# Giving every indirect DMA of a graph network kernel an index limit

### What is the reference?

```python
def reference(x, src, dst, edge_attr_3, edge_attr_32, edge_weight, ...):
    h = relu(layernorm(x))                      # layer 0: sums of edge attributes by src, then an MLP
    x = x + L0(h, edge_index, edge_attr_32, ...)        # segment_sum(edge_attr, src), batch norm, two matmuls
    h = relu(layernorm(x))                      # layer 1: messages from gathered rows
    x = x + L1(h, edge_weight, edge_attr_3, ...)        # Fj = features[src]; out.at[dst].add(msg)
    h = relu(layernorm(x))                      # layer 2: three rounds with edge weights
    x = x + L2(h, edge_index, edge_weight)              # segment_sum(norm * out[src], dst), clip
    h = relu(layernorm(x))                      # layer 3: three rounds without weights, batch norm
    return x + L3(h, edge_index, ...)                   # segment_sum(wn * z[src], dst), relu, batch norm
```

### Which lines change?

Two registers of GpSimd are set once: the last cell of `both` with its spare cells (10,240,511) and the last node row (3199). Every indirect DMA, add or gather, is given the one that fits its table as `bounds_check`: an index above the limit would be skipped and reported. No index of this kernel is above it, so the same bytes move to the same places. Nothing else is changed.

```diff
             pool.iota(spare[:, :], [[P, 4]], base=BIG, channel_multiplier=1,
                       allow_small_or_imprecise_dtypes=True).then_inc(s_const, 1)
 
+            last_entry = pool.to_reg(BIG + 4 * P - 1)
+            last_node = pool.to_reg(NP - 1)
+
             def add(first_c, n):
 
                 pool.wait_ge(s_idx, (first_c + n) // 2)
@@
                 for c in range(first_c, first_c + n):
                     pool.indirect_dma_start(both, bass.IndirectOffsetOnAxis(ap=sc_idx[:, c:c + 1], axis=0),
-                                            sc_val[:, c // 2, c % 2, :], None,
+                                            sc_val[:, c // 2, c % 2, :], None, bounds_check=last_entry,
                                             compute_op=ALU.add).then_inc(s_add, 16)
 
             def gather(s, ks):
@@
                 for k in ks:
                     pool.indirect_dma_start(gath[:, s % 2, k, :], None, feat_dram,
-                                            bass.IndirectOffsetOnAxis(ap=src_i[:, 4 * s + k:4 * s + k + 1], axis=0)).then_inc(s_gath[s % 2], 16)
+                                            bass.IndirectOffsetOnAxis(ap=src_i[:, 4 * s + k:4 * s + k + 1], axis=0),
+                                            bounds_check=last_node).then_inc(s_gath[s % 2], 16)
```

### Where does the old version spend its time?

The page is one execution under the profiler, slowest core; times in us unless marked ns, Lnnn a source line. Parts: engine busy times, 40 slices in busy tenths (PEclk is TensorE's granted clock), DMA queues, the critical chain, the costliest instruction groups (busy, mean ns, idle before and its releaser), DMA issues.

```text
span 3949.2 us, 69045 instructions
## 1 busy us (share of the span) xinstructions
PE 3232.9 (82%) x18235; PEld 2334.3 (59%) x18235; DVE 2873.3 (73%) x6330; ACT 2546.8 (64%) x3663; POOL 2122.2 (54%) x1582
## 2 busy tenths in 40 slices
PE   4778888888827899999999999999999554676776
PEld 3665555555516677887887788778877211222322
DVE  8889999999916789999999999999999211101111
ACT  5889999999825578888888888888887222200000
POOL 0016666666668788887888888878877000000000
PEclk8889999999957899999999999999999877787888
DMA  7982323332222222222222222223322899878665
GB/s 271 380 313 37 40 40 39 38 40 40 30 25 34 34 46 49 50 51 50 50 50 51 49 50 51 50 49 50 51 49 41 367 427 428 358 306 367 272 266 203
DMA packets 278978, 512.64 MB, mean 130 GB/s; under 512 B 151623, under 2 KB 201928, under 8 KB 261016
## 3 DMA queue, kind: packets, MB, share of 16 engines
q1 hardware_dynamic: 118120, 323.62, 22.7%
q0 software_dynamic: 137984, 39.44, 12.8%
q10 hardware_dynamic: 22832, 149.11, 9.1%
HBM read 360.07 MB, written 151.93 MB: 130 GB/s over the span
## 4 chain that ended last, share of the span: by engine, by line
DMA 27%; POOL 21%; PE 18%; issue 16%; DVE 15%; DVEq 2%; ACT 1%; ACTq 0%; another core or an unknown queue 0%; SPq 0%; POOLq 0%
POOL both L458 16%; DMA both<-kept 12%; PE ps L741 10%; PE ps L823 7%; POOL kept L467 5%; DMA adj_c<-kept 4%; DVE kept L1154 3%; DMA big<-adj_c 2%; DVE kept L1164 2%; DMA attr<-in_ea 2%; DMA big<-both 2%; DVE prod L1002 1%; DVE prod L1012 1%; PE ps L859 1%; DMA big<-adj_w 1%
## 5 line engine op out<-in xcount | busy, mean ns | idle before, releaser
L458 POOL DMA_INDIRECT both<-kept x784 | 1330.5, 1697 | 709.2 <-DMA both<-big 273.6
L741 PE MATMUL ps<-prod,big 128*128 128x170 f32 x7840 | 1210.8, 315 | 96.9 <-DVE prod L1002 96.7
L741 PEld LDWEIGHTS ps<-prod,big 128*128 128x128 f32 x7840 | 1160.5, 194 | 218.5 <-DVE prod L1002 212.0
L746 PE MATMUL ps<-prod,onehot 128*128 128x416 f32 x3136 | 812.2, 394 | 200.8 <-DVE prod L1012 156.0
L467 POOL DMA_INDIRECT kept<-feat_dram,kept x784 | 786.9, 1004 | 238.9 <-issue 127.7
L555 ACT ACTIVATE big<-iota_b,kept 128x256 f32<-128x256 f32 (+1 forms) x1568 | 914.5, 654 | 0.0
L1012 DVE SCALAR_TENSOR_TENSOR prod<-iota_a,kept,prod 128x832 fp32r<-128x832 f32 x784 | 806.0, 1080 | 48.7 <-DVE prod L1028 47.5
L746 PEld LDWEIGHTS ps<-prod,onehot 128*128 128x128 f32 x3136 | 568.4, 199 | 416.8 <-DVE prod L1012 368.2
L560 ACT ACTIVATE big<-big 128x2560 f32<-128x2560 f32 x196 | 458.0, 2337 | 359.9 <-PE ps L741 359.8
L795 PE MATMUL ps<-w2mix,kept 65*128 65x384 f32 x1568 | 564.0, 503 | 24.8 <-ACT kept L600 19.1
L1164 DVE TENSOR_REDUCE kept<-kept 128x80 f32<-128x1280 f32 x392 | 561.3, 1471 | 0.0
(11 more groups left out here) (171 smaller groups left out, 2483.5 us busy)
## 6 DMA issues: line engine op xcount, KB each, us to landing
both<-big ACTq DMA_DIRECT2D x40, 2000.0 KB, 8.2
big<-both SPq DMA_DIRECT2D x50, 1600.0 KB, 12.3
big<-adj_c SPq DMA_DIRECT2D x48, 1600.0 KB, 9.9
big<-adj_w SPq DMA_DIRECT2D x32, 1600.0 KB, 10.1
adj_c<-kept ACTq DMA_DIRECT2D x42, 800.0 KB, 36.3
adj_w<-kept ACTq DMA_DIRECT2D x32, 800.0 KB, 38.4
kept<-keys_dram SPq DMA_DIRECT2D x98, 256.0 KB, 3.2
kept<-keys_dram SPq DMA_DIRECT2D x196, 128.0 KB, 3.0
```

The source lines that it names most:

```text
L458: pool.indirect_dma_start(both, bass.IndirectOffsetOnAxis(ap=sc_idx[:, c:c + 1], axis=0), sc_val[:, c // 2, c % 2, :], None, compute_op=AL ...
L741: mm = pe.matmul(part_sums(n, part, width), onehot[:, q, k, mine], prod[:, q, k, 0:HI[n] * width], start=False, stop=False, skip_group_che ...
L746: mm = pe.matmul(part_sums(n, part, width), onehot0[:, q, k, mine], prod0[:, 4 * q + k, :, t, :], start=False, stop=False, skip_group_chec ...
```

### How fast was the old version?

| | |
|---|---|
| median of 3 runs | 3950.8 us (3942.61 to 3950.92) |
| the profiled execution | 3950.92 us, span 3949.2 us |
| TensorE | busy 3232.9 us, 82% |
| VectorE | busy 2873.3 us, 73% |
| ScalarE | busy 2546.8 us, 64% |
| GpSimd | busy 2122.2 us, 54%, nearly all of it in the two indirect DMA lines |
| granted TensorE clock | 0.917 of full speed over the span |

### What was expected?

The prediction took GpSimd's indirect DMAs to set the pace in three stretches: 352, about 160 and 978 of them, 1490 at 0.04 us each, add 60 us to 3950 us, giving 4010 us, between 3870 and 4130 us.

### Faster or slower?

Run time went up by 0.72%.

The kernel with the limits took 3975.38 us (median; 3973.3 to 3978.83) against 3948.12 us for the one before, a ratio of 1.0072 with an interval of 1.0054 to 1.0089. It is 27 us, or 0.7%, slower.

The account below looks back on a forecast made before the run.

Parts of the forecast that it names:

- d: Time the limit was taken to add to every GpSimd indirect DMA, add or gather: 0.04 us, 60 us in all.
- the catching-up steps: First 20 or so steps of phase 1, four adds and four gathers each: GpSimd leads, about 160 DMAs lengthen, 6 us.
- the long stretch: Later steps until 3060 us, two adds and four gathers each: 978 DMAs lengthen by 0.04 us each, 39 us.
- GpSimd's chain: From 279 to 1188 us, 352 back-to-back adds in groups of four decide when phase 1 may begin; 14 us added.
- GpSimd is full: Between 1500 and 3000 us GpSimd's busy time and gaps make 1501 us, so added time on 978 DMAs counts fully.
- The strongest way to the other side: All indirect DMAs: quicker code with a limit, each 0.1 us shorter, 51 us gained, 3900 us; faster had chance 0.38.

### Why the direction was right and the size wrong

**The main cause.** The limit makes each gather 66 ns longer on GpSimd (shortest 951 to 1017 ns), and GpSimd has almost no time to spare in the 9.2 us step of phase 1. With the limit on the gathers alone the kernel took 3973.1 us, with both limits 3975.38 us, and with the limit on the adds alone 3945.69 us, where the kernel before takes 3947 to 3948 us. With one gather fewer in each step, so that GpSimd has room, the kernel took 3931.51 us with and without the limits. And with no limit at all, but a 0.45 us memset on GpSimd in each step, it took 3973.24 us.

**The direction: right, and in part luck.** The forecast gave slower 0.44 and faster 0.38, as no row priced the limit. That added GpSimd time costs was reasoned from rows; that the limit adds any was a guess.

**The terms.** The forecast added one extra time d = 0.04 us for 352 adds ahead of phase 1 (14 us), for about 160 indirect DMAs of the catching-up steps (6 us) and for 978 of the long stretch (39 us). Measured: 0, 4.8 and 25.7 us. (The 978 are those of a 1500 us window; the whole stretch has 1056, 3 us more at that price.)

**That GpSimd's chain leads until phase 1 is under way: right, but it cost nothing.** VectorE waited 78.1 us for the first gathered rows before the change. But the adds, of which this chain is made, did not get longer at all: 1687 ns is their median there before and after (the 1.54 us of the forecast is the shortest). The term of 14 us is zero.

**The size of d: wrong.** The forecast took 0.04 us for every indirect DMA. Measured: 0.00 for an add, 0.07 for a gather. An instruction with the same 128 indices can thus have a different price for the same option, and the mean time of 8 to 13 ns for one index says nothing on it.

**The catching-up steps: right.** There GpSimd leads, and VectorE waited 140.9 us for gathers before. 20 steps with four gathers, 0.066 us each, make 5.3 us; 4.8 us were measured.

**The other step that failed: "GpSimd is full".** The forecast read GpSimd's busy time and gaps between 1500 and 3000 us, 1501 us of 1500, as work, and so counted each added microsecond in the long stretch in full. With the measured 0.066 us for a gather that would be about 175 steps x 4 x 0.066 = 46 us; 25.7 us were measured. That the forecast's own 39 us lie nearer is luck: it charged adds that cost nothing and too little for a gather. Part of the busy time was not work, and VectorE was as full: busy 1448 us of the same 1500. Two steps of the kernel before (L458 add; VectorE's L1135 and L1142, two of its ops with two SBUF inputs; start us, us):

```profile
1810.48 1.61 POOL L458 DMA_INDIRECT both<-kept  x1 [0.30 <-issue]
...
1810.51 0.27 DVE L1142 TENSOR_TENSOR kept<-kept 128x96 f32<-128x96 f32 x1
...
1819.20 0.25 DVE L1135 TENSOR_TENSOR kept<-kept 128x96 f32<-128x96 f32 x1
...
1819.50 1.94 POOL L458 DMA_INDIRECT both<-kept  x1 [0.30 <-issue]
...
1828.90 1.61 POOL L458 DMA_INDIRECT both<-kept  x1 [0.30 <-issue]
```

The same add takes 1.61 us in one step and 1.94 us in the next. The step without the long add is 1819.50 - 1810.48 = 9.02 us on GpSimd, the one with it 9.40 us; the mean is VectorE's 9.2 us. So GpSimd's own work is 9.02 us, it runs a little ahead of VectorE, starts an add just as VectorE begins its row of small ops, and is held for 0.33 us (read from where the long adds fall; see below), which puts it back. That hold, 0.17 us a step, was the room. The four longer gathers use it up: 4 x 0.066 is 0.26 us, of which 0.19 us show, as one gather of the 9.02 us step was already some 0.07 us over its shortest. GpSimd's own step becomes 9.21 us, as long as VectorE's. From then on a hold is no longer free. After the change (L461 add, L470 gather; L1139 is VectorE's first small op, at 1829.70 on the rows of the step to which the held gather belongs):

```profile
1811.74 1.61 POOL L461 DMA_INDIRECT both<-kept  x1 [0.30 <-issue]
...
1819.63 1.79 POOL L470 DMA_INDIRECT kept<-feat_dram,kept  x1 [0.30 <-issue]
...
1819.77 0.25 DVE L1139 TENSOR_TENSOR kept<-kept 128x96 f32<-128x96 f32 x1
...
1821.72 1.61 POOL L461 DMA_INDIRECT both<-kept  x1 [0.30 <-issue]
...
1829.70 0.26 DVE L1139 TENSOR_TENSOR kept<-kept 128x96 f32<-128x96 f32 x1 [0.76 <-DMA kept<-feat_dram,kept]
...
1830.93 1.61 POOL L461 DMA_INDIRECT both<-kept  x1 [0.30 <-issue]
```

A gather that is 1.02 us elsewhere took 1.79 us; that step lasted 1821.72 - 1811.74 = 9.98 us, the next one 9.21 us. The held gather put back the two gathers that complete its step's rows, and VectorE waited 0.76 us for them. Such waits make 17.7 us of the roughly 24 us that the 1500 us window lost (160 steps of 9.36 us for 9.21 us). From 1440 to 3030 us 25 gathers were held so, by 19.7 us together. In this kernel the loss in the long stretch is therefore mostly holds that used to be free. But the loss does not need them: with the 0.45 us memset in each step and no limit only 5 gathers were held, by 4.1 us together, and a step still took 9.32 us, since GpSimd's own step was 9.23 us at the shortest, already over VectorE's 9.21 us.

**What holds GpSimd** was not tried by itself. From 1440 to 3030 us in the eight traces of this case, every indirect DMA that was longer than the shortest of its kind by 0.3 us or more started between 0.3 us before and 0.3 us after the first of VectorE's small ops, which have both inputs in SBUF; all others were longer by 0.21 us at most. The Trainium skill, "SBUF — State Buffer", section "SBUF: two separate sides", says that such a VectorE op and a GpSimd op that reads SBUF exclude each other on a shared port pair, and that the one that starts second waits for the whole of the other. That the adds of 1.94 us and the gather of 1.79 us grew beside these ops fits it. The order does not: the held gather had started at 1819.63, 0.14 us ahead of VectorE's first small op at 1819.77, and yet it was the gather that took 0.77 us more while the VectorE op took its usual 0.25 us; and VectorE's op at 1810.51 took 0.27 us though an add had started at 1810.48. Nor is each instruction that starts there held. Of the 394 held ones in the eight traces 392 fall into every other step, those in which VectorE reads the second of the two gather buffers; after the change no gather of the other steps was held, though 81 started within 0.35 us of VectorE's first small op. No run here shows why.

**The strongest way to the other side** (quicker code for the form with a limit) did not happen: no instruction got shorter at its minimum. The mean add fell from 1697 to 1659 ns only since the adds of the long stretch are no longer held. In the long stretch the median add is 1606 ns in both kernels; the 1.94 us adds are gone after the change.

### What carries over to other kernels?

A queue whose busy time and gaps fill the span exactly is either the one that sets the pace or one that is held by a neighbour: compare the shortest, the median and the longest duration of the same instruction, and build the step from the unheld ones, before counting added time in full. Price an option for each form of an instruction, not for all at once, and leave the limit off gathers where GpSimd shares a step with another full engine, or make room there first: with room, the limit was free, and on the adds it was free everywhere.

### What did the runs show of the hardware?

- A limit on the index costs 66 ns on a gather of 128 rows of 384 bytes (951 to 1017 ns) and nothing on an accumulating scatter of 128 entries of 8 bytes (1538 and 1541 ns).
- The 0.30 us between two indirect DMAs of GpSimd takes in small work: two memsets of one column, together 0.15 us, moved the next DMA from 0.30 to 0.31 us behind the one before it. A memset of 0.45 us pushed it out to 0.61 us.
- Indirect DMAs of GpSimd that started within 0.3 us of the first of VectorE's small ops were longer by up to 0.9 us, almost only in every other step, and the profile shows the extra time as busy. What holds them stays open.
